# A Mamba block and a ternary FFN on eight cores: layer norm, decays and projection as one stage, slabs loaded singly, out_proj's first weights loaded early

**Trace summary.** How to read it: one execution, slowest core, us unless ns; L and a number is a source line. 1 busy time by engine, 2 the same in 40 slices (tenths; PEclk the granted TensorE clock), 3 DMA queues, 4 the chain that set the end, 5 groups by cost and what they waited for, 6 DMA issues and landing times.

```text
span 4988.4 us, 66683 instructions; the slowest of 8 cores (4914.6 to 4988.4 us)
## 1 busy us (share of the span) xinstructions
PE 4683.1 (94%) x24284; PEld 2229.1 (45%) x24284; DVE 2292.7 (46%) x2700; ACT 1354.7 (27%) x1978; POOL 634.1 (13%) x670
## 2 busy tenths in 40 slices
PE   3799899899999799999999999988999999999999
PEld 2345444444454445554444444433344444444444
DVE  5478777677787722226666666544410000000000
ACT  1466666566666424420000000000000000000000
POOL 0033332333332300000000000000000000000000
PEclk9899999999999899999999999999999999999999
DMA  7486877877877599857777777776742222222333
GB/s 188 113 190 169 188 182 175 181 174 193 189 174 183 159 319 293 281 191 230 229 229 228 228 228 228 263 228 222 225 135 76 76 76 76 76 76 76 110 116 112
DMA packets 255633, 883.91 MB, mean 177 GB/s; under 512 B 37840, under 2 KB 58832, under 8 KB 222416
## 3 DMA queue, kind: packets, MB, share of 16 engines
q1 hardware_dynamic: 131760, 475.59, 33.4%
q10 hardware_dynamic: 80640, 235.99, 15.7%
q0 software_dynamic: 42912, 168.05, 11.4%
HBM read 747.14 MB, written 174.59 MB: 185 GB/s over the span
## 4 chain that ended last, share of the span: by engine, by line
PE 83%; DMA 10%; DVE 3%; issue 1%; ACTq 1%; SPq 1%; ACT 1%; POOLq 1%; DVEq 0%; POOL 0%
PE pb L1349 35%; PE pb L585 17%; PE pb L1368 16%; PE pb L1066 8%; DMA arena<-dec_s 3%; DMA out<-arena 2%; PE pb L614 1%; DMA arena<-wu 1%; PE pb L618 1%; PE pb L636 1%; ACTq L1179 1%; PE pb L640 1%; DMA arena<-eac_s 1%; DMA arena<-wd 1%; DMA arena<-wg 1%
## 5 line engine op out<-in xcount | busy, mean ns | idle before, releaser
L1349 PE MATMUL pb<-arena 128*128 128x512 bf16 x8128 | 1754.9, 379 | 0.1
L1349 PEld LDWEIGHTS pb<-arena 128*128 128x128 bf16 x8128 | 795.3, 98 | 959.0 <-issue 0.6
L585 PE MATMUL pb<-arena 128*128 128x512 bf16 x5120 | 1177.6, 384 | 28.8 <-ACT arena L864 21.8
L1368 PE MATMUL pb<-arena 128*128 128x512 bf16 x4096 | 905.5, 384 | 44.0 <-DVE arena L1397 28.1
L585 PEld LDWEIGHTS pb<-arena 128*128 128x128 bf16 x5120 | 501.7, 99 | 616.8 <-issue 64.6
L1436 ACT ACTIVATE arena<-pb,c_scal 128x1024 bf16<-128x1024 f32 x128 | 142.5, 1114 | 2109.0 <-PE pb L1349 1571.2
L1385 DVE TENSOR_TENSOR arena<-arena,pb 128x1024 bf16<-128x1024 bf16 x128 | 156.3, 1221 | 1121.9 <-PE pb L1349 1105.9
L1368 PEld LDWEIGHTS pb<-arena 128*128 128x128 bf16 x4096 | 403.4, 99 | 545.8 <-issue 75.5
L707 DVE SCALAR_TENSOR_TENSOR arena<-arena,c_convw 128x512 f32<-128x512 bf16 (+2 forms) x576 | 510.4, 886 | 88.3 <-ACT arena L866 47.9
L1066 PE MATMUL pb<-arena 128*128 128x512 bf16 x2048 | 481.1, 382 | 25.1 <-DMA arena<-ynT_s 18.0
L1281 DVE SCALAR_TENSOR_TENSOR arena<-arena,c_scal 128x2048 bf16<-128x2048 f32 x192 | 451.5, 2352 | 20.4 <-DVE arena L1278 0.5
(11 more groups left out here) (112 smaller groups left out, 3003.7 us busy)
## 6 DMA issues: line engine op xcount, KB each, us to landing
tern_s<-arena POOLq DMA_DIRECT2D x192, 512.0 KB, 8.1
arena<-tern_s SPq DMA_DIRECT2D x192, 512.0 KB, 4.2
arena<-wd ACTq DMA_DIRECT2D x128, 512.0 KB, 8.3
arena<-wu SPq DMA_DIRECT2D x64, 1024.0 KB, 6.0
arena<-wg SPq DMA_DIRECT2D x64, 1024.0 KB, 8.1
arena<-wd SPq DMA_DIRECT2D x64, 1024.0 KB, 7.8
arena<-wps POOLq DMA_DIRECT2D x80, 512.0 KB, 20.2
arena<-x SPq DMA_DIRECT2D x32, 1024.0 KB, 8.7
```

The source lines that it names most:

```text
L585: mm = e.matmul(self.pb[n % 3], w[:, k * 128:(k + 1) * 128], self.xlnT()[:, k, tb * 512:(tb + 1) * 512], start=(k == 0), stop=(k == 15))
L1349: mm = e.matmul(self.pb[b + 2 * part + blk], self.ring(t)[:, k * 128:(k + 1) * 128], self.xT()[:, 4 * blk:4 * blk + 4, k, :], start=(k == ...
L1368: mm = e.matmul(self.pb[tt], self.h(8 * g8 + es)[:, tt * 128:(tt + 1) * 128], self.ring(2 * m + es // 4)[:, (es % 4) * 512:(es % 4 + 1) * ...
```

**Starting point.**

| what | value |
|---|---|
| time, median of 3 | 4985.35 us |
| profiled execution, its time / span of the slowest core | 4990.05 us / 4988.4 us |
| TensorE busy / VectorE / ScalarE / GpSimd | 94% / 46% / 27% / 13% |
| granted TensorE clock, 8 cores | 0.976 to 0.984 |
| projection slabs, L585, 5120 matmuls | 1177.6 us busy |
| out_proj, L1066, 2048 matmuls | 481.1 us busy |
| FFN, L1349 and L1368 | 1754.9 and 905.5 us busy |
| ScalarE, fp32 to bf16, 128x1024 (L1425) | 1.05 us each |

**Computes.**

```python
x = x + attn(layernorm(x), in_proj_w, conv_w, conv_b, dt_bias, A_log, D, norm_w, out_proj_w)
x = x + ffn(layernorm(x), W_up, W_gate, W_down)

def attn(u, ...):                       # a state-space scan, 64 heads in 8 groups, chunks of 256
    gate, hBC, dt = split(u @ in_proj_w, [4096, 4096 + 6144])
    hs, B, C = split(silu(conv1d(hBC, conv_w, 4 taps) + conv_b))
    dt = softplus(dt + dt_bias);  A_bt = -exp(A_log) * dt
    # decays: exp of cumulative sums of A_bt within a chunk; y from scores, decays, states
    y  = (Y_diag + Y_off + D * hs) * silu(gate)
    return norm_w * y * rsqrt(mean(y**2) + 1e-6) @ out_proj_w

def ffn(u, ...):                        # weights quantised to -1, 0, 1 times mean(|W|)
    return (silu(u @ wu.T) * (u @ wg.T)) @ wd.T
```

**Patch.** Only two constants are loaded ahead of layer norm 1, the others from GpSimd's queue. ScalarE normalises, with four input buffers in place of three and the statistics run one tile ahead. The dt product follows each tile; the join goes; the decays run inside the first unit, after its third slab, and the tables are written by 8 transfers in place of 64 in another layout. ScalarE's jobs shift by half a unit. GpSimd loads the next group's slabs singly between its scan operations. When step 123 is through, SyncE's queue loads a y tile and slabs 0 to 7 of out_proj, and slabs 8 to 15 after the last y.

```diff
@@ act_consts
-        for dst, src in self.consts:
-            e.dma_start(out=dst, in_=src).then_inc(self.s_const, 16)
-        e.wait_ge(self.s_const, 16 * len(self.consts))
-        e.activation(self.c_expa[:, :], self.c["alog128"], AF.Exp)
+        for dst, src in self.consts[:2]:
+            e.dma_start(out=dst, in_=src).then_inc(self.s_first, 16)
+        e.wait_ge(self.s_first, 32)
+
+    def pool_consts(self, e):
+        for dst, src in self.consts[2:]:
+            e.dma_start(out=dst, in_=src).then_inc(self.s_const, 16)
@@ x_buf
-        return self.vf(112 + 8 * (tt % 3), 2048)
+        return self.vf(112 + 8 * (tt % 4), 2048)
@@ act_ln1
+            if 0 < tt < 17:
+                st = self.st1(tt - 1)
+                e.wait_ge(self.s_lnb, tt)
+                if tt > 2:
+                    e.wait_ge(self.s_lntr, 2 * tt - 4)
+                e.activation(self.xl1(tt - 1), self.x_buf(tt - 1), AF.Identity, scale=st[:, 34:35],
+                             bias=st[:, 36:37]).then_inc(self.s_lnx, 1)
@@ pe_ln1
+            if tt == 1:
+                e.wait_ge(self.s_wdt, 16)
             if tt:
...
+                self.pe_dt_raw(e, tt - 1)
+
+    def pe_dt_raw(self, e, tt):
+        e.wait_ge(self.s_lnevV, tt + 1)
+        e.wait_ge(self.s_lnevA, tt + 1)
+        for k in range(16):
+            mm = e.matmul(self.pb[6 + tt // 8][:, (tt % 8) * 64:(tt % 8 + 1) * 64],
+                          self.xlnT()[:, k, tt * 128:(tt + 1) * 128],
+                          self.wdt[:, k * 64:(k + 1) * 64], start=(k == 0), stop=(k == 15))
+        if tt == 15:
+            mm.then_inc(self.s_dmm, 1)
@@ sp_dt
             for cp in range(2):
-                for g in range(8):
-                    r = cp * 64 + g * 8
-                    src = self.split[k][r:r + 8, :].rearrange("h (c l) -> h c l", c=8)
-                    dst = self.eac_s[:, cp, g] if k == 3 else self.dec_s[:, cp, g, k]
-                    e.dma_start(out=dst.transpose([1, 0, 2]), in_=src).then_inc(self.s_tab, 16)
-        e.wait_ge(self.s_tab, 16 * 67)
+                src = self.split[k][cp * 64:cp * 64 + 64, :].rearrange("h (c l) -> h c l", c=8)
+                dst = self.eac_s[:, cp] if k == 3 else self.dec_s[:, cp, k]
+                e.dma_start(out=dst.transpose([1, 0, 2]), in_=src).then_inc(self.s_tab, 16)
+        e.wait_ge(self.s_tab, 16 * 11)
@@ pe_fused
-        e.wait_ge(self.s_dtA, 7)
-        e.wait_ge(self.s_dtV, 4)
...
+                    if m + hf == 0 and i == 2:
+                        self.pe_dt(e)
@@ pe_decay
+        if q == 0:
+            e.wait_ge(self.s_dtA, 7)
+            e.wait_ge(self.s_dtV, 4)
@@ pool_fused
+                steps = dict(self.steps_of(m, hf))
+                if 0 in steps:
+                    self.pool_smult(e, steps[0])
+                if m % 4 == 0 and m and hf == 0:
+                    self.next_w(e, m - 1, 9)
+                if m % 4 == 3 and hf:
+                    self.next_w(e, m, 4)
+                if 0 in steps:
+                    self.pool_step(e, m, steps[0])
+                if m % 4 == 3:
+                    self.next_w(e, m, 5 * hf)
+                if 1 in steps:
+                    self.pool_step(e, m, steps[1])
+                if m % 4 == 3:
+                    self.next_w(e, m, 5 * hf + 1)
+                    self.next_w(e, m, 5 * hf + 2)
+                if 1 in steps:
+                    self.pool_smult(e, steps[1])
+                if m % 4 == 3:
+                    self.next_w(e, m, 5 * hf + 3)
+
+    def next_w(self, e, m, j):
+
+        if m < 31:
+            e.wait_ge(self.s_dn, 10 * m + j + 1)
+            self.load_w(e, 10 * (m // 4 + 1) + j)
@@ sp_fused
+            if q == 123:
+                self.load_first_wo(e)
+        self.load_wo(e, range(8, 16))
         for i in range(2):
             e.wait_ge(self.s_yw[i], 16 * 64)
+
+    def load_first_wo(self, e):
+
+        e.wait_ge(self.s_dn, 320)
+        e.wait_ge(self.s_wow, 16 * 56)
+        e.wait_ge(self.s_sil, 192)
+        e.wait_ge(self.s_cv, 4 * 192)
+        e.wait_ge(self.s_yw[0], 16 * 61)
+        e.dma_start(out=self.yn_buf(0).rearrange("p (s b) -> p s b", s=32), in_=self.ynT_s[8]
+                    ).then_inc(self.s_yn[0], 16)
+        self.load_wo(e, range(8))
+
+    def load_wo(self, e, ks):
+        for k in ks:
+            e.dma_start(out=self.wo_slab(k), in_=self.wo_b[k * 128:(k + 1) * 128, :]
+                        ).then_inc(self.s_wo[k], 16)
@@ yn_buf
-        return self.vb(176 + 8 * (tt % 2), 4096)
+        return self.vb(142 if tt == 0 else 176 + 8 * (tt % 2), 4096)
@@ act_out
-        for k in range(32):
-            e.dma_start(out=self.wo_slab(k), in_=self.wo_b[k * 128:(k + 1) * 128, :]
-                        ).then_inc(self.s_wo[k], 16)
+        self.load_wo(e, range(16, 32))
```

More of the change, by code:

```diff
@@ L81, in build @@
             ("convw", NSLAB * 4, F32, 128, None), ("convb", NSLAB, F32, 128, None),
-            ("mask_neg", 128, BF16, 128, None), ("dtb128", NH, F32, 128, 145.25),
+            ("mask_neg", 128, BF16, 128, None), ("dtb128", NH, F32, 128, 174.5),
             ("dcol", 32, F32, 128, None), ("nwcol", 32, F32, 128, None),
-            ("cums_pos", 128, F32, 128, 144), ("rev_strict", 128, F32, 128, 144.5),
-            ("alog128", NH, F32, 128, 145.5),
+            ("cums_pos", 128, F32, 128, 173.5), ("rev_strict", 128, F32, 128, 174),
+            ("alog128", NH, F32, 128, 152.75),
             ("minus_rows", 128, BF16, 128, 173), ("minus_rows", 128, BF16, 128, 173.25),
@@ L101, in build @@
         self.wo_b = scr("wo_b", (INTER, DM), BF16)
-        self.dec_s = scr("dec_s", (8, 2, 8, 3, 8, 128), BF16)
-        self.eac_s = scr("eac_s", (8, 2, 8, 8, 128), BF16)
+        self.dec_s = scr("dec_s", (8, 2, 3, 64, 128), BF16)
+        self.eac_s = scr("eac_s", (8, 2, 64, 128), BF16)
         self.tab_s = scr("tab_s", (8, 128, 3, 128), F32)
@@ L107, in build @@
         self.x2T_s = scr("x2T_s", (128, 8, 16, 128), BF16)
-        self.c_expa = self.vf(145.75, NH)
+        self.c_expa = self.vf(152.5, NH)
         self.sums = self.sb("abs_sums", 256, F32)
@@ L115, in build @@
         self.r1 = self.vf(165, 1024)
-        self.tabs = [self.vf(o, 1024) for o in (196, 200, 161)]
+        self.tabs = [self.vf(o, 1024) for o in (104, 108, 161)]
         self.split = [self.vb(o, 1024) for o in (181, 183, 189, 191)]
@@ L127, in _ @@
                 self.pe_ln1(e)
-                self.join(e)
-                self.pe_dt(e)
                 self.pe_fused(e)
@@ L138, in _ @@
                 self.dve_ln1(e)
-                self.join(e)
-                self.dve_dt(e)
                 self.dve_fused(e)
@@ L150, in _ @@
                 self.act_ln1(e)
-                self.join(e)
-                self.act_dt(e)
                 self.act_fused(e)
@@ L188, in declare @@
         s = self.sem
+        self.s_first = s("first_const_landed")
         self.s_const = s("const_landed")
@@ L201, in declare @@
         self.s_scal = s("scales_ready")
-        self.s_x = [s(f"x_landed{i}") for i in range(3)]
+        self.s_x = [s(f"x_landed{i}") for i in range(4)]
         self.s_lnst = s("ln1_stat_step")
         self.s_lnrs = s("ln1_rstd_step")
+        self.s_lnb = s("ln1_bias_done")
         self.s_lnx = s("ln1_normed")
@@ L277, in act_consts, with wait_consts @@
     def act_consts(self, e):
-        for dst, src in self.consts:
+        for dst, src in self.consts[:2]:
[3 more added lines that the diff above has]
+        for dst, src in self.consts[2:]:
             e.dma_start(out=dst, in_=src).then_inc(self.s_const, 16)
-        e.wait_ge(self.s_const, 16 * len(self.consts))
-        e.activation(self.c_expa[:, :], self.c["alog128"], AF.Exp)
+    def wait_consts(self, e):
+        e.wait_ge(self.s_const, 16 * (len(self.consts) - 2))
     def wtile(self, t):
@@ L290, in x_buf, with st1 @@
     def x_buf(self, tt):
-        return self.vf(112 + 8 * (tt % 3), 2048)
+        return self.vf(112 + 8 * (tt % 4), 2048)
     def xl1(self, tt):
-        return self.vb(136 + 4 * (tt % 2), 2048)
+        return self.vb((181, 192)[tt % 2], 2048)
+    def st1(self, tt):
+        return self.vf(189 + 0.25 * (tt % 4), 64)
     def xlnT(self):
@@ L299, in ln1_bank @@
     def ln1_bank(self, tt, half):
-        return self.pb[4 + 2 * (tt % 2) + half].bitcast(BF16)
+        return self.pb[2 * (tt % 2) + half].bitcast(BF16)
     def sp_ln1(self, e):
         for tt in range(16):
-            if tt >= 3:
-                e.wait_ge(self.s_lnx, tt - 2)
+            if tt >= 4:
+                e.wait_ge(self.s_lnx, tt - 3)
             e.dma_start(out=self.x_buf(tt), in_=self.x_in[tt * 128:(tt + 1) * 128, :]
-                        ).then_inc(self.s_x[tt % 3], 16)
+                        ).then_inc(self.s_x[tt % 4], 16)
     def dve_ln1(self, e):
-        for tt in range(17):
+        for tt in range(18):
             if tt < 16:
-                st = self.st2[:, 40 * (tt % 2):40 * (tt % 2) + 40]
```

(103 more changed lines are left out.)

**Predicted.** TensorE was taken to bound only the middle, stages with joins the start, and transfers the passage to out_proj. 4985 - 87 - 20 - 22 + 7 = 4863, put at 4868 us as the norm may stay transfer-bound; range 4830 to 4910.

**After the run.** The kernel needs nearly the same time, 0.28% less.

Over all timed runs the median of the changed kernel is 4982.94 us and that of the kernel before 4997.07 us; the ratio is 0.9972 (95% interval 0.9960 to 0.9984), about 14 us less. Forecast were 4868 us. The executions in which a die ran at a lower clock are left out of every ratio.

What follows compares the result with a forecast made beforehand.

Steps and rivals of the forecast that it cites:

- Start: Up to the first decay product: constants, norm and join shortened, product at about 132 us instead of 219; gain 87 us.
- Scan: Middle: TensorE waits 66.8 us for decay rows; slabs loaded singly start earlier and come spread; 20 us less.
- Passage: Last y write to last first-pass out_proj matmul, 65 us: early loads leave about 41 us of matmuls; 22 less, 7 back.
- the queue: In the tail, loads of C's decays and y queue behind the early out_proj slabs; 7 us back.
- The other side: Early slabs, later decays and Pool queue waits lengthen 32 units by 4 us, 128 us; near 4990 us; within 2% 0.28.

Runs made afterwards that it cites:

- the merged start alone: Changed kernel with slab loads put back to bursts of five and the early out_proj loads removed; ratio to the kernel before 1.0007 (0.9978 to 1.0036).

**Why the prediction was wrong.**

**What happened.** The merged start brings the scan 54 us forward (third unit at 194.6 for 248.8 us), but the scan then takes longer at each change of weights: with the merged start alone the kernel took 1.0007 (0.9978 to 1.0036) of the time before, its scan stage 1491 in place of 1426 us. Slabs loaded one by one win some 35 us of that back, and the early out_proj loads lose 18 us again. The slowest core is left with 14 us (0.28%), the median core with 2.

**Start: a gain of 87 us was forecast, 54 came.** The end state was forecast well: first slab near 90, first decay product at 132 us; measured 90.9 and 133.4. The step that failed was reading the old start's end from the chain of waits, which enters the slabs at 184.99 us. In the kernel before not every queue waits for the tables: TensorE waits only for the decays and its weights. It had begun slabs at 143 us, and stood after three of them, because ScalarE, which must empty their results, did wait for the tables. TensorE before, 138 to 206 us (slabs are L585, L614 is the first decay product), and what it waited for, 135 to 210 us:

```profile
142.47 12.05 PE L585 MATMUL pb<-arena 128*128 128x512 bf16 x48 [3.61 <-DVE arena L507]
176.29 5.29 PE L585 MATMUL pb<-arena 128*128 128x512 bf16 x16 [21.78 <-ACT arena L864]
...
202.26 0.59 PE L614 MATMUL pb<-c_mask_neg,c_ident_b 128*128 128x512 bf16 x2
```

```profile
PE pb L585 <- ACT arena L864: 21.8, 1, 21.8
```

So the first decay product came at 202 us, not 219: 17 of the missing 33 us. Another 14 are a wait that was missed: ScalarE does its jobs in order, the first job's load goes out only after the tables, and the 17.1 us wait for it delays the emptying of a gate slab and with it TensorE by 9.2 us (18 us from the first decay product to the second unit, 4 before).

**Scan: 20 us less were forecast, 38 us more came.** This is the step that cost the most: the forecast counted a gain at the start as a gain at the end and priced the middle by the order of the slab loads alone. That part was right in sign: with bursts put back into the changed kernel the time rose from 0.9972 to 1.0037 of the time before. What it lacked was that the change of weights, in which the next ten slabs are loaded, itself got dearer. In the traces the transfers fill all 16 engines while slabs are loaded, and with the merged start alone the two units (of ten slabs and four scan steps each) around the first change move the same 20 MB at 171 in place of 196 GB/s, with TensorE busy equally long (94.14 and 93.80 us). Over the scan TensorE's waits for decay rows rise from 66.8 to 126.7 us.

Two causes inside one core were tried and are out. The new layout of the decay table leaves 24 rows to 3 DMA engines in place of 12 (8 completion marks in place of 17 for each pair of loads, whose second load has 3 engines in both): read over 8 engines the kernel stays at 0.9970, and put into the kernel before it leaves the time within the spread of that kernel's runs. The place of ScalarE's load of its third job: put back with the merged start alone, it leaves 1.0034; moved in the kernel before, 0.9998. The Trainium skill, "DMA: Bandwidth & Descriptors", "Why a DMA increments its semaphore by 16 and not by 1", says that a transfer runs on the largest number of engines up to 16 that divides the slowest dimension of both sides; the marks agree.

Why the change of weights got dearer stays open. The 12.9 us that it costs over two usual units before become 22.8 us with the merged start alone. The traces point in part to the two cores of a pair, which now come to their slab loads together: 1 to 4 us apart at the first change, 9 to 10 us with the old start. Over ten kernels the excess falls with the pair's distance in time (where the start is merged and slabs come in bursts, from 29 us within 3 us to 17 us at 20 to 30 us), while other pairings show next to nothing (correlation -0.71 against -0.25 to +0.02). The Trainium skill, "HBM Reference", "Specifications (TRN2)", says that two cores share one memory domain and its bandwidth; the trace agrees in that only this pairing matters. But at the same distance of 6 to 15 us the excess is 16.3 us with the old start and 21.1 us with the merged one, so more than half of the growth has another source. ScalarE's jobs, which run half a unit later, were not put back, and no run sets the distance alone.

**Passage: 15 us less were forecast, about 18 us more came.** The forecast had the right danger, rows that queue behind early slabs, and sized it at 7 us against 22 us of gain. The matmuls of the first pass took the 41 us that it gave them, once they ran (1745.55 to 1787.04 us); the mis-sized term is the queue. The trace has 15.04 us for one row of C's decays and 25.71 us for the second y tile, each behind eight slabs in SyncE's queue, and TensorE stands 24.1 us at the beginning of the first pass, with eight slabs and one tile loaded ahead: its fifth block, multiplied along with the first four from the first slab on, needs that second tile. Without the early loads the passage fell from 126 to 110 us and the time to 0.9936 of that before. The Trainium skill, "DMA: Bandwidth & Descriptors", "Queues, rings and completion order", says that each engine takes a queue's descriptors in order; both delays agree.

**The other side.** The way named there, early slabs and new waits that lengthen all 32 units by 4 us, did not come: the units away from a change of weights kept 44.2 and 44.6 us. The gain was eaten, but in two units out of four and in the passage.

**What to carry to other kernels.**

Time won ahead of a stage whose transfers fill the engines need not be won at the end: undo everything but the won part in one run to see. When the time is that of the slowest core, look at the others too: here the slowest gained 14 us and the median core 2. A chain of waits shows the step that came last, not when an engine began; read the old start of a stage from its first instruction. Put transfers that are loaded ahead behind the critical ones of the same queue; here a first pass that needs two tiles gained nothing from having one tile and part of its weights early.

**What was not expected of the hardware.**

- The cost of loading ten slabs goes with the neighbour: with the merged start and bursts 29 us of excess where a pair's two cores begin it within 3 us, 17 us where they are 20 to 30 us apart, with the same program and the same bytes. That is a reading of traces, not a run that sets the distance.
- Rows brought over 3 DMA engines in place of 12 or 8 cost nothing that the times show (0.9970 with 8 beside 0.9972 with 3).
- Full DMA engines say little of what moves: while slabs are loaded the packets' time fills 0.98 and 1.01 of theirs, at 200 GB/s with the merged start alone and 217 before.
